# Three expert loops of a four-layer transformer kernel, written out step by step in place of register loops

**Trace summary.** How to read it: one execution, slowest core, us unless ns; L and a number is a source line. 1 busy time by engine, 2 the same in 40 slices (tenths; PEclk the granted TensorE clock), 3 DMA queues, 4 the chain that set the end, 5 groups by cost and what they waited for, 6 DMA issues and landing times. The chain is left out here.

```text
span 1440.3 us, 22375 instructions
## 1 busy us (share of the span) xinstructions
PE 996.1 (69%) x6407; PEld 574.5 (40%) x6408; DVE 687.0 (48%) x2298; ACT 505.3 (35%) x1002; POOL 482.5 (34%) x756
## 2 busy tenths in 40 slices
PE   4699998769983699747888830999607851999300
PEld 1133333426563366522333320566405530777200
DVE  6588888262335133355556440333334982633222
ACT  2388787522211133124454410333205540323100
POOL 2422430034500400425454317000161575322475
PEclk7599999869955899955555655899857975899755
DMA  5254643299999211123443201111111111444212
GB/s 197 68 172 148 200 154 121 74 419 417 422 381 410 87 38 40 37 86 120 139 138 118 76 8 51 37 42 42 37 48 49 59 50 57 123 137 137 72 52 68
DMA packets 113711, 184.74 MB, mean 128 GB/s; under 512 B 13690, under 2 KB 86156, under 8 KB 103764
## 3 DMA queue, kind: packets, MB, share of 16 engines
q1 hardware_dynamic: 102340, 163.15, 32.4%
q0 software_dynamic: 9216, 18.89, 4.5%
q10 hardware_dynamic: 2064, 1.57, 0.3%
HBM read 66.78 MB, written 116.39 MB: 127 GB/s over the span
## 5 line engine op out<-in xcount | busy, mean ns | idle before, releaser
L665 DVE TENSOR_REDUCE a_neg_max<-bank 128x1 f32<-128x512 f32 x256 | 163.2, 684 | 46.9 <-PE bank L860 44.8
L725 ACT ACTIVATE wb<-bank 128x512 f32<-128x512 f32 x256 | 145.3, 599 | 49.5 <-PE bank L882 49.1
L2040 POOL DMA_INDIRECT e_back<-rows_out,e_pos x48 | 45.5, 948 | 240.8 <-DMA rows_out<-e_y 137.3
L2293 PE MATMUL bank<-ident,e_xs 128*128 128x128 f32 x192 | 56.0, 295 | 90.2 <-DMA e_xs<-rows_in 52.1
L660 DVE CUSTOM_DVE_ANT_0 bank<-bank,a_tri 128x128 f32<-128x128 f32 (+1 forms) x256 | 84.4, 388 | 61.3 <-PE bank L855 61.0
L882 PE MATMUL bank<-a_QS,a_KS 51*128 51x256 bf16 x512 | 93.8, 280 | 17.1 <-DMA a_QS<-a_m_rows 9.8
L860 PE MATMUL bank<-a_KS,a_QS 48*128 48x512 bf16 x256 | 98.9, 419 | 7.4 <-DMA a_QS<-a_q_dram 6.6
L2399 DVE COPY e_xT<-bank 128x128 f32<-128x128 f32 (+1 forms) x96 | 40.3, 419 | 112.2 <-PE bank L2293 110.5
L2031 POOL DMA_INDIRECT rows_in<-xn,e_pos x48 | 46.6, 970 | 134.8 <-SPq L1116 86.6
L2405 DVE TENSOR_TENSOR e_h<-e_silu,bank 128x512 f32<-128x512 f32 x64 | 44.1, 688 | 89.9 <-PE bank L2310 45.3
L900 PE MATMUL bank<-wb,a_V 128*9 128x256 f32 x1024 | 80.2, 387 | 7.4 <-ACT wb L725 5.8
(11 more groups left out here) (345 smaller groups left out, 2249.6 us busy)
## 6 DMA issues: line engine op xcount, KB each, us to landing
rows<-wb SPq DMA_DIRECT2D x17, 4096.0 KB, 29.9
rows_in<-wa SPq DMA_DIRECT2D x8, 1024.0 KB, 9.5
wa<-in_f_w SPq DMA_DIRECT2D x8, 1024.0 KB, 7.0
rows_out<-e_y SPq DMA_DIRECT2D x32, 256.0 KB, 2.4
a_KS<-a_k_dram SPq DMA_DIRECT2D x32, 192.0 KB
wa<-in_f_w SPq DMA_DIRECT2D x8, 768.0 KB, 7.2
wb<-in_f_w SPq DMA_DIRECT2D x8, 768.0 KB, 24.7
a_QS<-a_q_dram SPq DMA_DIRECT2D x56, 96.0 KB
```

The source lines that it names most:

```text
L665: nc.vector.tensor_reduce(least, a_bank[(2 * n + t) % 3][:, :], AX.X, ALU.max, negate=True).then_inc(max_done, 1)
L725: nc.scalar.activation(E[:, h % EBUFS, 512 * u:512 * u + 512], b_bank[u][:, :], ACT.Exp).then_inc(exp_done, 1)
L2040: pool.indirect_dma_start(out=back[:, n % BACK, :], out_offset=None, in_=rows_out[:, :], in_offset=bass.IndirectOffsetOnAxis(ap=pos[:, n:n ...
L2293: return nc.tensor.transpose(x_bank[:, P * j:P * j + P], xs[:, k % 4, P * j:P * j + P], c.ident[:, :])
```

**Timings so far.**

- time, median of 3 runs (range): 1439.2 us (1430.29 to 1440.43)
- profiled execution, span: 1440.3 us, 22375 instructions
- TensorE busy (matmul): 996.1 us (69%)
- VectorE, ScalarE, GpSimd busy: 687.0, 505.3, 482.5 us
- layer 1's expert steps: within 500 to 580 us: TensorE busy 76.39 of 80.00 us
- layer 3's expert steps: within 1214 to 1348 us
- layer 3's loop, 1259.00 to 1319.50 us: TensorE busy 58.06, VectorE 22.21, ScalarE 19.22 us, granted clock 1.00, DMA share 0.50
- layer 3's gather behind it, 1348 to 1440 us: GpSimd busy 60.66 us
- TensorE idle ahead of instructions by "issue", 1259 to 1335 us: matmuls of L2293 2.1 us; weight loads of L2339, L2293, L2353 8.2, 6.3, 1.9 us

**Reference program.**

```python
# layer 1: 8 gated experts (the last one shared by all tokens), one routed expert per token
probs = jax.nn.softmax(x @ w_router);  topk_vals, topk_idx = jax.lax.top_k(probs, 2)
exp_out = (x @ w_up[e]) * jax.nn.silu(x @ w_gate[e]) @ w_down[e]         # 128 -> 512 -> 128
out = 2.0 * topk_vals[0] * exp_out[topk_idx[0]] + shared(x)
# layer 2: 8 gated experts, two per token, weights softmax of the two logits
out = sum(tok_w[e] * ((jax.nn.silu(x @ w1[e]) * (x @ w3[e])) @ w2[e]) for e in top2)
# layer 3: 64 narrow experts, four per token
out = sum(sigmoid_logit[e] * (jax.nn.relu(x @ keys[e]) @ values[e]) for e in top4)   # 128 -> 128 -> 128
```

**Modification.**

`in_slots` loses its register loop: all slots of the three expert phases are written out, on SyncE, GpSimd (layer 3), TensorE, ScalarE and VectorE, with s = 0 and k as a plain number. Waits and DMA addresses that were computed from the loop's register become constants. `early`, which loads the next step's table entry a step ahead, did so only for k < 5; it now does so in every slot that has a next step. The expert's address itself stays in a register.

```diff
-def in_slots(nc, eng, T, slot, first=2):
-    for k in range(first + 4):
+def in_slots(T, slot):
+
+    for k in range(T + 2):
         slot(0, k)
-    with eng.Fori(4, T - 4, 4) as s:
-        s = nc.s_assert_within(s, 4, T - 8, skip_runtime_bounds_check_because="the loop goes by fours")
-        for k in range(first, first + 4):
-            slot(s, k)
-    for k in range(first, 6):
-        slot(T - 4, k)
...
-                in_slots(nc, sp, T, slot, first=1)
+                in_slots(T, slot)
...
-                    in_slots(nc, pool, T, slot, first=1)
+                    in_slots(T, slot)
...
-                    if alive(s, k, 1) and k < 5:
+                    if alive(s, k, 1):
                         held[name(s), k + 1] = entry(s, k + 1)
...
-                in_slots(nc, pe, T, gated_slot if m.gated else narrow_slot)
+                in_slots(T, gated_slot if m.gated else narrow_slot)
...
-                in_slots(nc, act, T, slot)
+                in_slots(T, slot)
...
-                in_slots(nc, dve, T, slot)
+                in_slots(T, slot)
```

**Estimate beforehand.** It took layer 2 to be bound by TensorE's matmuls and layer 3's steps by table loads in TensorE's queue. Savings of 8 us (3.41 us a step) to 18 us (3.0), 12 taken, gave 1427 us, between 1414 and 1441.

**Outcome.** Faster: a run takes 0.92% less time than it did.

| | before | after |
|---|---|---|
| time, median (range), 8 runs each | 1436.55 us (1428.91 to 1443.85) | 1422.74 us (1416.3 to 1430.78) |
| ratio, 95% interval | | 0.9908 (0.988 to 0.9936) |
| profiled execution: span, instructions | 1440.3 us, 22375 | 1414.7 us, 21261 |
| layer 1, first transpose of the first to that of the last step | 504.32 to 574.14: 69.82 us | 499.63 to 569.13: 69.50 us |
| layer 2, the same | 902.48 to 1023.57: 121.09 us | 892.87 to 1014.32: 121.45 us |

The kernel is 0.9% faster, about 13 us. The two profiled executions lie 25.6 us apart, more than the medians: 9.4 us of that arose before layer 3's experts (1219.14 against 1209.75), 4.7 us of it even before layer 1's, where the program is the same, and runs of one kernel spread by 14 to 15 us.

A forecast was written before the change was run, and what follows sets the result against it.

The forecast's parts named there:

- Nothing in layers 1 and 2: Expert loops of layers 1 and 2: no gain, as layer 2's register work is hidden behind matmuls, TensorE busy 128.04 of 131.00 us.
- In layer 3, steps differ by their table loads: Layer 3's loop: steps of 4.24, 4.12, 3.41 and 3.17 us differ by three, two, one, no loads, about 0.3 us each.
- No step waits any more for a load that it has just issued: Layer 3, TensorE's queue: written out, every step loads one entry a step ahead; the branch and two of six loads go.
- A step costs 3.41 us or less; 8 to 18 us in all, 12 taken: Layer 3, six turns: 8 us saved at 3.41 us a step, 18 us at 3.0; 12 us taken, giving 1427 us.
- The third slot of the turn: Layer 3's loop: the step with one load, 3.41 us, taken as what every written-out step should cost at most.
- The taken term: Layer 3's expert steps: the 12 us saving chosen for the forecast of 1427 us.
- The gather starts earlier by as much: Behind layer 3's loop: the gather starts when the loop's last store lands, TensorE being on the chain of waits throughout.
- Straight-line code could stall on its fetches: Instruction queue: some 25 fetches more, 1.0 us each, half exposed, layer 3's gain lost: about 1452 us; over 1% slower, chance 0.10.

**Why the prediction was right about the time, and wrong about what the time consists of.**

Predicted were 1427 us, from 1439.2; measured were 1422.74, against 1436.55 in the runs taken together, a ratio of 0.9908.

The main cause: in layer 3 the expert slots of TensorE wait for register work in its own queue, and the loop made it do more: it loads two entries again in each turn and computes eight addresses again. With the loads and the address arithmetic of the loop put back into written-out code, layer 3's expert stretch went from 109.9 to 119.8 us, of 126.7 with the loop. The arithmetic put back alone made it 116.7, the two further loads per four slots alone 114.1. The other 6.9 us belong to the loops themselves, and not to TensorE's alone: with only that one written out the stretch took 115.6 us, 5.7 more than with all of them, with 8.2 us of waits for rows that SyncE and GpSimd load. If these parts add up, about 1.2 us (6.9 - 5.7) are left for TensorE's own loop, its branches and the waits that it computed from its register; that was not isolated. How the other queues' loops cost these last 5.7 us stays open, as rows also came late (9.7 us of waits) in a run without any loop.

- *Nothing in layers 1 and 2.* Right: their steps take 69.50 and 121.45 us where they took 69.82 and 121.09. The same loads hide there behind matmuls that fill 128 of 131 us.
- *In layer 3, steps differ by their table loads.* Half right. Three, two, one and none are the loads in the slots' code; between the first transposes, from which the slot times were read, lie two, two, one and one. And the first two slots also computed eight address operations each again, 112 in the whole layer, which stood in the trace of before and which the prediction did not name. This is the step that failed: the slots did not differ by their loads alone. With a loop that loads once per slot but computes the addresses in every slot (208 operations) and moves the entries along, the kernel became slower than before, at a ratio of 1.0045.
- *No step waits any more for a load that it has just issued.* It does not matter: loads put back to the start of their own slot took 559 ns each instead of 302, and four slots took 12.04 us instead of 11.88.
- *A step costs 3.41 us or less; 8 to 18 us in all, 12 taken.* Most slots came to 2.9 to 3.0 us and the stretch gained 16.8 us. The third slot of the turn was no clean measure of one load: 12 of the first product's address operations lie in it (1283.20 to 1286.61) and 4 in the fourth, where a slot needs 8, and its last product's addresses were there already. The taken term was too small by 4.8 us for the stretch, while the whole program's ratio gives about 13 us, within its interval of 9 to 17. That 12 us came so close is in part luck: they were taken between what slots of 3.41 and of 3.0 us would give, and not added up from loads, branches and waits. The saved loads alone were worth 4.3 us in their own experiment, and the other queues' loops, of which the prediction says nothing, came to 5.7 us.
- *The gather starts earlier by as much.* Right: from the last store to the end it takes 95.1 us, 94.5 before.
- *Straight-line code could stall on its fetches.* The fetches of the two instruction queues grew from 46 and 45 packets to 59 and 52, 20 more where some 25 were feared, and the time fell; a cost of half of them is not to be seen in slots of 2.9 us.

The Trainium skill, "Advanced Engine Details and Errata", section "Sequencer Loop", has an engine's sequencer read one instruction after the other, push engine instructions into a queue and start a control instruction itself, while other engine instructions can be read and queued. The trace agrees in part: a 559 ns load at the head of a slot left the slots at 3.0 us, but eight operations of 36 ns, with a copy, made such slots 3.1 to 3.7 us.

The Trainium skill, "DMA: Bandwidth & Descriptors", section "Latency and other measured facts", puts the floor of a tensor_load at about 600 ns. The traces differ: 302 ns in the median in the kernel after, 294 at the least in any run; the measurement decides.

**What to carry to other kernels.**

Count every register instruction in an engine's queue, not only the slow ones: group the queue's operations by line in both forms of the code, and look for values that are computed again because a loop turn does not keep them. Where matmuls are small (here of 128x128, about 0.3 us each) the queue's arithmetic can set the pace; where they fill the time, as in layers 1 and 2 here, writing a loop out gained nothing. When one engine's queue gets faster, look next at the queues that feed it.

**What was not expected of the hardware.**

- Register arithmetic between small matmuls is not hidden, and costs more than its own duration: 128 operations of 36 ns are 4.6 us (128 x 0.036), and put back alone, with 16 copies of entries, they lengthened layer 3's expert stretch by 6.8 us. Thirteen further loads of 303 ns are 3.9 us (13 x 0.303) and, with 13 operations that join them, lengthened it by 4.3 us.
- The recorded duration is not the time that such an operation holds the queue. In the traces two of them in a row start 97 ns apart in the median, 96 at the least, though each is recorded with 36 ns. The instruction behind a load starts about 380 ns after the load's start, where the load is recorded with about 300. By these steps the 16 operations in four slots would hold the queue for 1.6 us (an estimate, 16 x 0.097), by their recorded durations for 0.6 us (16 x 0.036). With them put back alone, four slots took up to 1.7 us more (13.57 against 11.88), and sixteen slots 4.4 us more (53.51 against 49.10), 1.1 us for four: more than the recorded durations.
- TensorE's shortest slots of layer 3 are 2.66 us, where they are mostly 2.9 to 3.0 us after the change. A load does not rule them out: two such slots in a row, with one load in each, followed on late rows in the kernel that loads at the slot's own start (1247.25 to 1252.57). It seems that the queue had run ahead while TensorE waited; what the last 0.3 us per slot would give was not tried.
